# Router and normalisation staged in quarters, inverse roots on GpSimd, and unread products on TensorE

## What was changed

Both parts of what the title says come with a new order of the work around them:

- Each inverse deviation is now an add and a power of -0.5 on GpSimd; the square root on ScalarE and the reciprocal on VectorE are gone. In the first layer it is done by quarters (four tiles), and GpSimd scales the fourth tile of each quarter.
- Router, sigmoid, choice and marks go by quarters in place of halves. In the second layer the normalisation of the first twelve tiles moves into the last batch of attention, and their router products, scores and part of the choice into its tail.
- `hs` (the shared expert's product) is computed after the choice, and its second product follows chunks 1 to 4 of the slots.
- The first chunk's slot range is computed ahead of the other seven.
- The last chunk's combination goes part by part (high, middle, low), each when that part is ready.
- `keep_clock`: products of `ident` with itself that nobody reads: 8 at the start, then 12 (first layer) or 8 (second) once the last scores are there, and 8 more after the third quarter is marked.
- Some constants are cast, and `hidden` is cleared, on GpSimd in place of VectorE.

```diff
+            def inverse_root(ln, part):
+                tiles = LN_TILES[ln][part]
+                q = slice(tiles[0], tiles[-1] + 1)
+                pool.wait_ge(s_var, PARTS_BEFORE[ln] + part + 1)
+                nc.gpsimd.tensor_scalar(std[:, q], meanvar[:, q, 1], EPS, None, ALU.add).then_inc(s_eps, 1)
+                pool.wait_ge(s_eps, PARTS_BEFORE[ln] + part + 1)
+                nc.gpsimd.tensor_tensor(rstd[:, q], std[:, q], minus_half[:, :].to_broadcast([P, len(tiles)]), ALU.pow)                    .then_inc(s_rstd, 1)
...
+            for g in range(4):
+                inverse_root(0, g)
+                pool.wait_ge(s_rstd, g + 1)
+                i = 4 * g + 3
+                nc.gpsimd.tensor_scalar(xn[:, i, :], x[:, i, :], meanvar[:, i, 0:1], rstd[:, i:i + 1],
+                                        ALU.subtract, ALU.mult).then_inc(s_xn_pool, 1)
...
+            def keep_clock(count, to=7):
+                for _ in range(count):
+                    mm(bank[to][:, 0:P], ident, ident, start=True, stop=True)
...
                 if n == 0:
                     pe.wait_ge(s_wr, 16)
+                    keep_clock(8)
                     for g in range(4):
+                        ln_transposes(ln, g)
+                        router(n, g)
+                    pe.wait_ge(s_ws, 64)
+                    shared_gate_up(0)
...
-                shared_down(0)
-                shared_down(1)
-
                 if n == 0:
-                    pe.wait_ge(s_cast, 3)
-                pe.wait_ge(s_sel, 2 * n + 2)
-                pe.wait_ge(s_sc, 2 * n + 2)
+                    pe.wait_ge(s_cast, 2)
+                pe.wait_ge(s_sc, 4 * n + 4)
+                keep_clock((12, 8)[n])
+                pe.wait_ge(s_marked, 4 * n + 3)
+                keep_clock(8)
+                pe.wait_ge(s_sel, 4 * n + 4)
...
-                shared_down(2)
-                shared_down(3)
...
+                    if 1 <= c < 5:
+                        shared_down(c - 1)
...
+                def near_combine_last():
+                    c = CH - 1
+                    for part, ready in ((0, s_hi), (1, s_mid), (2, s_yw)):
+                        pe.wait_ge(ready, CH * (n + 1))
...
                 for p in range(3):
                     attention_step(B, p, B % 2, tail=True)
-                    ln_transposes(2, p)
+                    if p == 0:
+                        pe.wait_ge(s_max, B * H)
+                        router(1, 0)
+                        ln_transposes(2, 1)
+                    if p == 1:
+                        router(1, 1)
+                        ln_transposes(2, 2)
+                        pe.wait_ge(s_pt, B * H)
+                        router(1, 2)
...
-                nc.scalar.activation(std[:, q], std[:, q], ACT.Sqrt).then_inc(s_std, 1)
...
-                for r in range(2):
-                    tiles = range(TILES // 2 * r, TILES // 2 * (r + 1))
...
+                for r in range(2 * n, 4):
+                    choose_groups(n, r)
+                    choose_experts(n, r)
...
+                slot_ranges(slice(0, 1))
                 one_hot_tiles(0)
+                slot_ranges(slice(1, CH))
                 one_hot_tiles(1)
...
                 invert_sums(B, -1)
+                normalise_group(2, range(4, 8))
                 scale_y(B, -2)
-                token_scales(2, 0)
-                normalise_group(2, range(4))
+                normalise_group(2, range(8, 12))
+                for i in (12, 13):
+                    vec.bn_stats(stats[:, i, :], x[:, i, :])
+                choose_groups(1, 0)
                 scale_y(B, -1)
-                normalise_group(2, range(4, 12))
+                choose_experts(1, 0)
                 add_o(B - 1)
+                dve.wait_ge(s_oadd, B)
...
+                choose_groups(1, 1)
+                normalise_tokens(2, 1)
+                choose_experts(1, 1)
```

More of the change, by code:

```diff
@@ L281, in macaron_block @@
         SHARED_BANK = (0, 2, 1, 3)
+        LOGITS_AT = (((4, 0), (5, 0), (6, 0), (7, 0)), ((2, 0), (3, 0), (5, 0), (4, 0)))
         NEAR_BANK = (1, 5)
-        LN_TILES = ([range(TILES)], [range(TPB), range(TPB, TILES)], [range(12), range(12, TILES)])
-        PARTS_BEFORE = (0, 1, 3)
-        LN_BANK = ((0, 1, 2, 3), (5, 6, 7, 7), (0, 1, 2, 3))
+        LN_TILES = ([range(4 * g, 4 * g + 4) for g in range(4)], [range(TPB), range(TPB, TILES)], [range(12), range(12, TILES)])
+        PARTS_BEFORE = (0, 4, 6)
+        LN_BANK = ((0, 1, 2, 3), (5, 6, 7, 7), (2, 1, 0, 1))
         PROLOGUE = ("kv0", "kv1", "kT0", "kT1")
@@ L420, in attention_batch @@
                 widen(b, 4)
+                if last:
+                    inverse_root(2, 0)
                 widen(b, 5)
@@ L424, in attention_batch @@
                 widen(b, 6)
+            nc.gpsimd.memset(minus_half[:, :], -0.5)
+            for g in range(4):
[4 more added lines that the diff above has]
+                                        ALU.subtract, ALU.mult).then_inc(s_xn_pool, 1)
             pool.wait_ge(s_const, 16)
+            nc.gpsimd.tensor_copy(tri[:, :], tri_f).then_inc(s_cast, 1)
+            nc.gpsimd.tensor_copy(before[:, :], before_f).then_inc(s_cast, 1)
+            nc.gpsimd.memset(hidden[:, :, :, :], 0.0)
             for i in range(FAST):
@@ L438, in _ @@
             widen(B, -1)
+            inverse_root(2, 1)
             gather(1)
@@ L451, in ln_transposes, with router @@
                 last.then_inc(s_xt, 1)
+            def keep_clock(count, to=7):
+                for _ in range(count):
+                    mm(bank[to][:, 0:P], ident, ident, start=True, stop=True)
+            def router(n, g):
+                pe.wait_ge(s_xnT, 8 * n + g + 1)
+                to, at = LOGITS_AT[n][g]
+                for i in range(4 * g, 4 * g + 4):
+                    last = mm(bank[to][:, at + i % 4 * E:at + (i % 4 + 1) * E], xnT[:, i * P:(i + 1) * P],
+                              w_router[:, :], start=True, stop=True)
+                last.then_inc(s_rt, 1)
@@ L453, in ffn, with shared_gate_up @@
+            def shared_gate_up(r):
+                for w, o in ((w_sg, 0), (w_su, 2)):
+                    for half in range(2):
+                        last = mm(bank[r + o][half * I:(half + 1) * I, :], w[:, :],
+                                  xnT[:, (2 * r + half) * 512:(2 * r + half + 1) * 512], start=True, stop=True)
+                last.then_inc(s_sgu, 1)
             def ffn(n):
                 ln = 2 * n
[L456 to L463, removed]
@@ L476, in ffn @@
+                    pe.wait_ge(s_ws, 64)
+                    shared_gate_up(0)
+                else:
                     ln_transposes(ln, 3)
-                    router(3)
-                if n == 0:
-                    pe.wait_ge(s_ws, 64)
-                for r in range(2):
[L482 to L486, removed]
+                    router(n, 3)
+                    shared_gate_up(0)
@@ L584, in down @@
                     last.then_inc(s_dn, 1)
+                def near_combine_last():
+                    c = CH - 1
+                    for part, ready in ((0, s_hi), (1, s_mid), (2, s_yw)):
+                        pe.wait_ge(ready, CH * (n + 1))
+                        if part == 0:
+                            pe.wait_ge(s_noh, CH * (n + 1))
+                        for b, cols in ((0, slice(0, NEAR)), (1, slice(NEAR, FT))):
+                            covering = [q for q in range(4) if WINDOWS[q][0] < cols.stop and WINDOWS[q][1] > cols.start]
+                            for q in covering:
+                                t0, t1 = max(WINDOWS[q][0], cols.start), min(WINDOWS[q][1], cols.stop)
+                                at = W_AT[q] + t0 - WINDOWS[q][0]
+                                last = mm(bank[NEAR_BANK[b]][:, t0 - cols.start:t1 - cols.start],
+                                          yw[:, 4 * c + q, part, :], near_onehot[:, c % 2, at:at + t1 - t0],
+                                          start=False, stop=(q == covering[-1] and part == 2), skip_group_check=True)
+                            if part == 2:
+                                last.then_inc(s_nsum, 1)
                 def near_combine(c):
@@ L600, in near_combine @@
                                           start=(c == 0 and q == covering[0] and part == 0),
[L601 to L606, removed]
+                                          stop=False, skip_group_check=True)
+                    last.then_inc(s_ncmb, 1)
                 gather_transposes(0)
@@ L775, in attention_step @@
                         o_proj(b, p - 3)
+                    if last and p == PAIR - 1:
+                        pe.wait_ge(s_pcopy, use(b, "q3", last) + 1)
+                        ln_transposes(2, 0)
                 pe.wait_ge(s_first_xn, 1)
@@ L821, in copy_xnT, with score, mark, load_table @@
                 nc.scalar.copy(xnT[:, g * 512 + at:(g + 1) * 512], bank[LN_BANK[ln][g]][:, at:512]).then_inc(s_xnT, 1)
-            def ffn(n):
```

(134 more changed lines are left out.)

47 lines of the change are left out of this document (21 added, 26 removed).

## What the kernel has to compute

```python
x = x + 0.5 * ffn(layernorm(x))          # first layer
x = x + attention(layernorm(x))
x = x + 0.5 * ffn(layernorm(x))          # second layer, same weights

def ffn(tokens):                         # per block of 128 tokens, 16 blocks, 128 channels
    scores = sigmoid(tokens @ router_w)                        # 64 experts in 8 groups
    group_scores = scores.reshape(t, 8, 8).max(axis=-1)
    masked = where(expert in top 4 groups, scores, 0.0)
    topk_w, topk_idx = top_k(masked, 8)
    topk_w = 2.5 * topk_w / clip(topk_w.sum(-1), 1e-9)
    # each expert takes its first 64 tokens of the block, in order
    pos = cumsum(onehot) - onehot; valid = pos < 64
    expert_out = (silu(dispatch @ gate_w) * (dispatch @ up_w)) @ down_w
    out = sum(expert_out[topk_idx, pos] * topk_w * valid)
    return out + (silu(tokens @ shared_gate_w) * (tokens @ shared_up_w)) @ shared_down_w
```

## Baseline

| what | value |
|---|---|
| median of three runs | 500.32 us (499.0 to 500.65) |
| the profiled execution | 501.31 us, span 499.4 us |
| busy: TensorE / VectorE / ScalarE / GpSimd | 416.1 / 342.5 / 310.8 / 189.4 us |
| chain that ended last, by engine | TensorE 59%, VectorE 11%, issue 10%, ScalarE 8%, GpSimd 7% |
| granted TensorE clock, 25 to 40 us / 40 to 56 / 56 to 75 | 0.75 / 0.50 / 0.81 |
| granted TensorE clock, 412 to 425 us / 425 to 440 / 440 to 460 | 0.74 / 0.50 / 0.78 |
| TensorE busy, 25 to 40 us / 412 to 425 us | 7.55 of 15 us / 4.93 of 13 us |
| VectorE busy, 25 to 40 us / 412 to 425 us | 12.17 of 15 us / 11.71 of 13 us |
| four transposes of 128x128 fp32 at 16.94 us / at 90.07 us | 1.06 us / 0.66 us |
| first gather issued on the chain, first layer / second | 45.79 us / 432.82 us |

### One profiled run, no edit

One profiled execution on the slowest core, in us unless ns is written; L12 is line 12 of the kernel. 1 busy time (PEld: TensorE's weight loads), 2 busy tenths in 40 slices (PEclk: granted clock), 3 DMA queues, 4 the chain that ended last, 5 costly groups with the idle time before them and its releaser, 6 DMA issues.

```text
span 499.4 us, 11752 instructions
## 1 busy us (share of the span) xinstructions
PE 416.1 (83%) x3536; PEld 300.0 (60%) x3536; DVE 342.5 (69%) x1517; ACT 310.8 (62%) x1013; POOL 189.4 (38%) x245
## 2 busy tenths in 40 slices
PE   0946789964799999997999979999999683678994
PEld 0825567742477676774776756777766462556772
DVE  4797588877766676754766646667677379758873
ACT  1456545431788788875887857888878554654541
POOL 2002777003353633622626335337332000277700
PEclk9985599997899999997999999999999977559998
DMA  8952222001001011011011110111111020222202
GB/s 258 416 178 60 78 74 75 15 3 43 23 22 44 23 43 44 23 45 24 21 38 26 43 24 22 42 28 37 32 33 24 1 84 1 60 78 77 78 11 86
DMA packets 24080, 29.18 MB, mean 58 GB/s; under 512 B 7888, under 2 KB 18256, under 8 KB 23760
## 3 DMA queue, kind: packets, MB, share of 16 engines
q1 hardware_dynamic: 20800, 21.41, 14.9%
q0 software_dynamic: 3072, 6.30, 4.7%
q10 hardware_dynamic: 144, 0.76, 0.5%
HBM read 15.87 MB, written 4.19 MB: 40 GB/s over the span
## 4 chain that ended last, share of the span: by engine, by line
PE 59%; DVE 11%; issue 10%; ACT 8%; POOL 7%; DMA 3%; SPq 0%; ACTq 0%; DVEq 0%; POOLq 0%
PE bank L706 9%; PE bank L728 9%; PE bank L598 5%; POOL bufB L370 5%; PE bank L697 5%; PE bank L694 5%; PE bank L740 4%; PE bank L679 4%; PE bank L649 3%; PE bank L715 2%; PE bank L582 2%; PE bank L556 2%; PE bank L492 2%; DMA x<-x_dram 1%; PE bank L543 1%
## 5 line engine op out<-in xcount | busy, mean ns | idle before, releaser
L370 POOL DMA_INDIRECT bufB<-gather_table,token_u x64 | 65.1, 1018 | 95.8 <-DVE token_u L1115 76.9
L927 ACT COPY bufB<-bank 128x384 f32<-128x384 f32 x128 | 61.4, 480 | 49.0 <-PE bank L706 41.4
L404 POOL TENSOR_TENSOR inv_wide<-rinv,const 128x256 f32<-128x256 f32 x64 | 47.2, 738 | 81.6 <-DVE rinv L1331 81.6
L706 PE MATMUL bank<-const,bufC 128*128 128x128 f32 x384 | 69.1, 289 | 0.5 <-ACT bufC L920 0.5
L1343 DVE TENSOR_TENSOR bufB<-bank,bufB 128x256 f32<-128x256 f32 x64 | 27.1, 424 | 57.3 <-ACT bufB L933 57.3
L920 ACT ACTIVATE bufC<-bufB,nmax 128x256 f32<-128x256 f32 x128 | 64.1, 501 | 0.0
L706 PEld LDWEIGHTS bank<-const,bufC 128*128 128x128 f32 x384 | 41.9, 142 | 36.0 <-issue 31.5
L918 ACT ACTIVATE bufC<-bufB,nmax 128x128 f32<-128x128 f32 x128 | 52.3, 408 | 8.2 <-DVE nmax L1353 8.1
L395 POOL TENSOR_TENSOR bufA<-bufA,const 128x512 f32<-128x512 f32 x32 | 37.6, 1177 | 50.2 <-DMA bufA<-bufA 50.2
L1353 DVE CUSTOM_DVE_ANT_0 bufB<-bank,const 128x256 f32<-128x256 f32 x128 | 53.6, 419 | 0.0
L1350 DVE CUSTOM_DVE_ANT_0 bufB<-bank,const 128x128 f32<-128x128 f32 x128 | 35.9, 280 | 9.7 <-issue 7.6
(11 more groups left out here) (163 smaller groups left out, 906.4 us busy)
## 6 DMA issues: line engine op xcount, KB each, us to landing
bufA<-bufA SPq DMA_DIRECT2D x128, 64.0 KB, 2.0
w_gu<-gate_up_dram SPq DMA_DIRECT2D x1, 4096.0 KB, 12.8
w_down<-down_dram SPq DMA_DIRECT2D x1, 2048.0 KB, 17.1
gather_table<-xn SPq DMA_DIRECT2D x2, 1024.0 KB, 10.5
x<-x_dram SPq DMA_DIRECT2D x4, 256.0 KB, 6.3
gather_table<-wdense SPq DMA_DIRECT2D x2, 512.0 KB, 4.0
bufB<-gather_table,token_u POOLq DMA_INDIRECT x64, 2.7
const<-shape_constants_dram ACTq DMA_DIRECT2D x1, 747.0 KB, 5.1
```

The costliest lines, as they stand in the source:

```text
L370: nc.gpsimd.indirect_dma_start(out=rows[:, j, :], out_offset=None, in_=table, in_offset=bass.IndirectOffsetOnAxis(ap=token_u[:, j:j + 1], ...
L706: last = nc.tensor.transpose(bank[4 + h % 2][:, t * P:(t + 1) * P], pr[:, h % 4, t * P:(t + 1) * P], ident)
L927: nc.scalar.copy(pT[:, h % 4, :], bank[4 + h % 2][:, 0:3 * P]).then_inc(s_pt, 1)
```

## Expected

Where the change acts, VectorE and the handovers around it were taken to bound the kernel. Gains of 7 + 8 + 3 + 1 + 0.5, about 19.5 us, less 0.8 us, gave 481.6 us, between 475 and 488 us.

## On the chip

New time over old: 1.0121, so slower.

The changed kernel takes 506.56 us (median of four runs, 504.19 to 507.77) beside 500.49 us of the kernel before (499.0 to 501.54): a ratio of 1.0121, with a 95% interval of 1.0086 to 1.0155. It is slower by about 6 us, where 19 us less were forecast. The profiled execution took 505.79 us, with a span of 503.9 us (before 499.4). Ratios are taken over fast runs alone: one slow run, 506.37 us of the kernel with the copy put first, is left out of its ratio and not of its median.

The account below looks back on a forecast made before the run.

Parts of the forecast that it names:

- forecast 7: First layer: 6 us from prefix sums starting earlier, the rest from ranging one chunk first; 7 us in all.
- forecast 8: Second layer: 7 us from the choice starting beside attention's tail and 1 us for the ranges.
- a cost of 0.8 us: Shared work moved behind the choice: 0.8 us taken off the summed gains.
- gain 7 us: Second layer: table load leaves the tail, choice starts some 10 us earlier; VectorE still has about 20 us, so 7 us.
- start at 31.5 us: First layer: prefix sums start about 31.5 us instead of 37.3, a gain of 6 us.
- save 1.2 us: First layer: ranging one chunk first takes about 1.2 us off the three range operations starting with the one at 39.69 us.
- save 1.5 us in each layer: Last combination: with two of three parts done ahead, about 1.5 us go in each layer, 3 us together.
- save 1 us at attention's start: Attention's start: the root on GpSimd saves perhaps 1 us.
- a gain of 0.5 us: Unread products lie in waits and speed the prefix sums by half a microsecond; 0.5 us counted in all.
- The rival: From the experiments, not the prediction: unread products hold TensorE ahead of the prefix sums and are the cost; no chance given.
- The way to the other side: GpSimd's power takes several microseconds, VectorE waits every quarter, unread products end late: about 503 us; chance of slower 0.03.
- Its other half: Ahead of the prefix sums: the unread products end after the last marks; part of the case giving about 503 us.

## Afterwards

### Why the prediction was wrong

The forecast was 481.6 us; the kernel takes 506.56 us, slower than before. The main cause of the outcome is the order in two queues, TensorE's and ScalarE's, each of which the change filled with work ahead of what the chain needs. With the shared expert's second product taken out of the slot chunks alone the kernel took 502.14 us, with one copy put ahead of one mark on ScalarE alone 501.40 us, and with both 495.64 us, below the 500.56 us of the kernel before.

That explains the loss and not the whole miss: with both orders mended the kernel gains 4.9 us where about 19 were forecast. In that kernel's trace the first layer's first gather comes 0.4 us earlier than before (forecast 7), and from the first query-key products to the second layer's first gather it takes 5.2 us less (forecast 8).

- The shared work moved behind the choice was given a cost of 0.8 us; this term was mis-sized. Its second product stands between the slot chunks on TensorE, at half of the full clock (granted 0.50 from 40 to 56 us) 2.00 us a group. It lengthens the way from the first gather to the experts by 3.1 us in the first layer (7.48 to 10.59) and 3.4 us in the second (7.34 to 10.70): 6.5 us. In the first layer that is more than the 1.9 us by which the gathers start earlier; in the second they start 1.9 us later as it is. TensorE's mean busy share doesn't show this cost: from 40 to 56 us it was busy for 9.75 us of 16 before, but each chunk's products are a link in a loop with VectorE and ScalarE.
- The largest shortfall: the second layer's choice was to start beside the tail and gain 7 us. It does start at 399.71 us, 8.1 us earlier, but the prefix sums came 1.8 us later. ScalarE's marks of the first quarter, waiting for VectorE until 403.9 us, stood ahead of a copy that the last output projection needs; the last two projections lay 7.10 us apart, 3.68 us with the two calls swapped. The forecast counted VectorE's work there and put the order on ScalarE at nothing. One table load did leave the tail, but another came into it: 1.28 us at 396.09 us, on the chain of waits (before, at 405.88).
- The first layer's prefix sums were to start at 31.5 us and started at 35.30. (The terms given, a start at 16.5 us, 12.8 us less 1 and marks of 1.2 us, add up to 29.5 us.) The choice started at 17.45 us, and two things were missed. By quarters it takes 15.14 us, not 12.84 less 1 us: a call on half the columns takes more than half the time, as the group maximum with 0.41 us a quarter and 0.69 us a half. And the marks stood on ScalarE behind Silu, and that behind TensorE's shared products: the choice ended at 32.59 us and the marks at 35.25. With the marks put first the prefix sums started at 34.03 us, in an execution whose products on TensorE were also faster, so how much of this the order brings stays open.
- Ranging one chunk first was to save 1.2 us. The first slot products did start earlier behind the base product by that (1.93 us in place of 3.15, though two groups of shared products that stood there before are gone too), but VectorE ranges the other seven chunks and writes the next one-hot tiles before it reads the first chunk's result at 40.88 us, and from base product to first gather it took 7.06 us, before 6.68. Nothing was gained.
- The last combination was to save 1.5 us in each layer. From the last chunk's down products to the transposes of the sum it takes 6.87 us in place of 7.30: 0.4 us in each layer. The first of its parts still waits for the one-hot tiles.
- The root on GpSimd was to save 1 us at attention's start and costs 0.5 us: from the transposes of the sum to those of the first normalised tiles 4.10 us in place of 3.60. The add and the power take 0.23 and 0.73 us there, the square root and the reciprocal took 0.20 and 0.17 us, and the table load of 1.28 us had lain in a wait.
- The unread products were counted as a gain of 0.5 us. In the second layer they held the prefix sums by 1.75 us and sped them by nothing, and without any of them the kernel took 504.20 us, still slower than before. The rival, that they are the main cause, falls.
- The way to the other side that was named, about 503 us by a power of several microseconds on GpSimd, came near the time for another reason. In the first layer the power takes 1.04 us a quarter, and VectorE waited for it 2.0 us in all four quarters together. Its other half, unread products that end after the last marks, came true in the second layer.

On both queues the Trainium skill bears, in the page "PSUM — Partial Sum Buffer", section "Engine vs sequencer instructions": "ScalarE/VectorE/GpSimdE queues are strict FIFO", while products of TensorE start and complete in program order. The trace agrees: a copy whose source was ready at 401.65 us started at 404.73 us, behind marks that started at 403.92 us, and the slot products of 43.67 us came right behind the shared products of 41.67 us, in the order of the program.

### What to carry to other kernels

When work is moved off one engine's chain, write down for each other engine what now stands ahead of what the chain needs in its queue, and what that waits for; a call that waits for a slow engine must not stand ahead of one that a third engine needs. A loop of small handovers between engines looks idle on each of them, but its period is what counts: 2 us put into the 1.40 us chunks set the period at once, while the same products in waits of 1 to 2 us before the loop cost little. That holds while the waits are there: when the marks came 2.5 us earlier, these products stood on the chain again and only 0.4 us reached the first gather. A start that comes earlier is a gain only once the next wait is seen to end earlier too.

### What the runs showed of the hardware

The same products at the same place take different times from one execution to the next. In the changed kernel's trace the second group's transposes take 0.60 us at 15.59 us; in the execution with the shared products moved they take 1.06 us at 16.67 us, behind the same unread products. These are the durations of TensorE's two clock levels: in the kernel before four such transposes take 0.66 us at 90.07 us, at a granted clock of 1.00, and 1.09 us at 53.27 us, at 0.50. The profile's granted clock reads 1.00 at both of the early places, so here the durations tell the level and that reading doesn't. Behind the same 8 unread products, none (shared products moved) to all four (marks first) of the first layer's groups of transposes took 0.60 us.

With the shared products moved, the shared gate and up products ended at 33.4 us in place of 30.1, and, through Silu and the marks, the prefix sums started at 38.63 us in place of 35.30: an order on ScalarE made 3 us depend on a clock. The 8 unread products at the start take 3.75 us (9.36 to 13.1 us) and delay the first transposes from 10.43 us (without them) to 12.91 us; the choice started at 17.50 us without them and at 17.45 us with them.

The power on GpSimd grows with its columns: 0.73 us for 128x2, 1.04 us for 128x4, 2.30 us for 128x12, 2.62 us for 128x14.
